# Block 0's v projection split over two layers, its weights staged through ScalarE, and work moved around at the borders of layers

**Trace summary.** The page is one execution under the profiler, slowest core; times in us unless marked ns, Lnnn a source line. Parts: engine busy times, 40 slices in busy tenths (PEclk is TensorE's granted clock), DMA queues, the critical chain, the costliest instruction groups (busy, mean ns, idle before and its releaser), DMA issues.

```text
span 1525.7 us, 32210 instructions; the slowest of 8 cores (1516.0 to 1525.7 us)
## 1 busy us (share of the span) xinstructions
PE 1491.5 (98%) x11538; PEld 1056.4 (69%) x11538; DVE 924.1 (61%) x2006; ACT 528.9 (35%) x1008; POOL 115.8 (8%) x188
## 2 busy tenths in 40 slices
PE   7999999999998999998999999999999999999998
PEld 3346888884445778787467777778747777778853
DVE  4779676755588566664357656565445755566434
ACT  4345657434233333331134333333104423333211
POOL 1000101011231000000010000000011000000000
PEclk9899999999999999999999999999999999999999
DMA  8973977895857687698476768769748578878742
GB/s 283 286 223 114 247 182 222 189 219 185 210 170 180 159 181 184 157 223 197 153 187 201 179 148 200 177 154 231 201 159 222 172 182 156 186 164 183 196 124 97
DMA packets 183930, 285.44 MB, mean 187 GB/s; under 512 B 121440, under 2 KB 121568, under 8 KB 182752
## 3 DMA queue, kind: packets, MB, share of 16 engines
q1 hardware_dynamic: 162560, 203.68, 50.2%
q0 software_dynamic: 21216, 79.70, 22.8%
HBM read 246.65 MB, written 37.75 MB: 186 GB/s over the span
## 4 chain that ended last, share of the span: by engine, by line
PE 91%; DVE 3%; DMA 2%; issue 2%; ACT 1%; DVEq 0%; POOL 0%; SPq 0%; ACTq 0%; POOLq 0%
PE ps L913 50%; PE ps L961 13%; PE ps L807 7%; PE ps L784 6%; PE ps L748 6%; PE ps L982 4%; PE ps L819 3%; PE ps L836 2%; PE ps L856 2%; DMA ringP<-wp 1%; DMA xn<-xr 1%; DVE tbuf L1412 0%; DMA xb<-x 0%; DVE tbuf L1410 0%; DVE h L1439 0%
## 5 line engine op out<-in xcount | busy, mean ns | idle before, releaser
L913 PE MATMUL ps<-h,ringF 128*128 128x256 f16 x6400 | 722.7, 274 | 4.1 <-DVE ringF L1328 3.9
L913 PEld LDWEIGHTS ps<-h,ringF 128*128 128x128 fp8e4 x6400 | 623.0, 98 | 101.5 <-issue 16.1
L1109 ACT ACTIVATE P<-T,mng 128x384 f16<-128x384 f32 (+2 forms) x256 | 149.5, 585 | 158.4 <-DVE mng L1522 142.2
L961 PE MATMUL ps<-ringF,h 128*128 128x512 fp8e4 x800 | 178.2, 379 | 0.0
L1522 DVE CUSTOM_DVE_ANT_0 T<-ps,mask 128x384 f32<-128x384 f32 (+2 forms) x256 | 124.6, 527 | 36.7 <-PE ps L836 36.7
L961 PEld LDWEIGHTS ps<-ringF,h 128*128 128x128 f16 x800 | 78.3, 98 | 93.7
L748 PE MATMUL ps<-xn,ringF 128*128 128x512 f16 x512 | 114.7, 382 | 1.4 <-ACT xn L1054 1.4
L1500 DVE TENSOR_TENSOR s<-s,ps 128x512 f32<-128x512 f32 x56 | 38.2, 686 | 122.7 <-PE ps L913 83.4
L807 PE MATMUL ps<-xn,ringP 128*128 128x512 f16 x384 | 93.1, 386 | 6.2 <-DVE qT L1400 3.7
L748 PEld LDWEIGHTS ps<-xn,ringF 128*128 128x128 fp8e4 x512 | 50.4, 99 | 62.8 <-issue 3.5
L1504 DVE TENSOR_TENSOR s<-s,ps 128x512 f32<-128x512 f32 x56 | 38.4, 686 | 91.2 <-PE ps L913 66.4
(11 more groups left out here) (138 smaller groups left out, 1531.1 us busy)
## 6 DMA issues: line engine op xcount, KB each, us to landing
ringF<-k SPq DMA_DIRECT2D x130, 512.0 KB, 5.1
ringF<-w1s SPq DMA_DIRECT2D x96, 512.0 KB, 4.7
ringP<-wp POOLq DMA_DIRECT2D x56, 512.0 KB, 10.0
ringF<-w0s SPq DMA_DIRECT2D x24, 512.0 KB, 6.3
ringF<-w2s SPq DMA_DIRECT2D x24, 512.0 KB, 4.3
stage<-wp POOLq DMA_DIRECT2D x8, 1024.0 KB, 10.3
w1s<-ringF POOLq DMA_DIRECT2D x16, 512.0 KB, 4.7
ob<-x POOLq DMA_DIRECT2D x32, 256.0 KB, 6.3
```

The source lines that it names most:

```text
L913: ins = e.matmul(ps[bk][:, fc * 256:fc * 256 + 256], w[:, col:col + 128], a[:, kc * 256:kc * 256 + 256], start=fresh and fc == 0 and kc == ...
L961: ins = e.matmul(ps[bk][:], a[:, kc * 256 + c * 128:kc * 256 + c * 128 + 128], w[:, kc % 8 * 512:kc % 8 * 512 + 512], start=fresh and kc = ...
L1109: e.activation(dst, src, AF.Exp, bias=mng[:, col:col + 1], scale=-1.0, accum_out=sums[:, col:col + 1]).then_inc(a_exp, 1)
```

**Old kernel.**

| | before |
|---|---|
| time, median of 3 | 1526.36 us (1525.47 to 1792.79) |
| profiled execution | 1527.22 us, span of its slowest core 1525.7 us (cores 1516.0 to 1525.7) |
| TensorE matmuls | 1491.5 us busy, 98% of the span |
| VectorE | 924.1 us, 61% |
| ScalarE | 528.9 us, 35% |
| GpSimd | 115.8 us, 8% |
| DMA | 285.44 MB, mean 187 GB/s |
| q/k units of eight matmuls (L807), 48 of them | 93.1 us, so 1.94 us each |
| layer 2 products of 32 matmuls (L913, `ringF`), 200 of them | 722.7 us, so 3.61 us each |

**Reference program.**

```python
xn = layernorm(x)                        # (8, 2048, 1024), over the last axis
q, k, v = split_heads(xn @ in_proj_w.T)  # 16 heads of 64
q, k = rope(q), rope(k)
scores = (q @ k.T) * 64 ** -0.5          # causal, a window of 250 keys
s = merge_heads(softmax(scores) @ v) @ out_proj_w.T
w = lambda kb: where(kb, 1.0, -1.0)      # kb: boolean kernels
h = relu(s0 * (concat([xn, -xn]) @ w(k0))) * 2     # k0 (2048, 4096): layer 1
h = relu(s1 * (h @ w(k1))) * 2                     # k1 (4096, 4096): layer 2
g = silu(s2 * (h @ w(k2)))                         # k2 (4096, 1024): layer 3
out = x + s * g
```

**Patch.**

- Block 0: v's first two weight tiles go through the staging buffers and a ScalarE cast, in one sequence with the q/k tiles (`STAGED`, `CASTS`); v's last two tiles are loaded by the casting queue into free parts of `h2` once the last q/k unit is done. Four v units move from layer 1 to steps 5, 8, 11 and 14 of layer 2, and the other four to the end of layer 1.
- Beginning: ScalarE runs one Ln before anything waits for it; the order of statistics, normalization and evictions changes; one group of six warming matmuls goes.
- End of block 0's layer 1: the last q unit uses another bank, the last k's rope goes into layer 2, and one ScalarE cast comes before the layer 2 loop.
- Block 1: the weight sums `d_sums(7)` leave the end of layer 1 for steps 0, 1 and 3 of layer 2.
- Blocks 2 and 3: layer 2's first product stands ahead of the first scores.
- `LN_SLOT` has other steps in blocks 0 to 2.

```diff
@@ -32,14 +32,16 @@
 TSUM = {5: 0, 6: 1, 7: 2, 4: 3}
-LN_SLOT = {0: [5, 19, 33, 47], 1: [36, 41, 46, 51], 2: [36, 41, 46, 51], 3: []}
+LN_SLOT = {0: [12, 24, 36, 47], 1: [35, 40, 44, 49], 2: [35, 40, 44, 49], 3: []}
 WO_TILE = [0, 2, 3, 1]
...
 OUT_TILE = [(0, 0), (1, 0), (2, 1), (3, 1), (2, 0), (3, 0), (0, 1), (1, 1)]
-ROUNDS0 = ([["f"] * 4, ["f"] * 4 + ["q", "k"]] + [["f", "f", "q", "f", "f", "k", "v"]] * 6 + [["q", "v", "v", "k"]])
+ROUNDS0 = [r.split() for r in ("f f f f", "f f f f q k", "f f q f f k", "f f q f f k", "f f q f f k",
+                               "f f q f f k v", "f f q f f k v", "f f q f f k v", "q v k")]
 ROUNDS = [r.split() for r in ("f f f f", "f f f f", "f f f f", "f f v f f v", "f f v f f q", "f f k f f",
                               "f f f f", "f f f f", "v")]
-CASTS = {1: [0, 1], 2: [2], 3: [3], 4: [4], 5: [5, 6], 6: [7]}
+STAGED = [("qk", 0), ("qk", 1), ("qk", 2), ("qk", 3), ("qk", 4), ("v", 0), ("v", 1), ("qk", 5), ("qk", 6), ("qk", 7)]
+CASTS = {(1, 3): 0, (2, 1): 1, (2, 4): 2, (3, 3): 3, (4, 3): 4, (5, 1): 5, (5, 3): 6, (5, 4): 7, (6, 3): 8, (7, 3): 9}
 FIRST_IN_B = {0: 8, 1: 1, 2: 1, 3: 1}
@@ -58,7 +60,7 @@
         return 5 + vn % 2
-    return 7 if qn == 15 else 3 + qn % 2
+    return {14: 2, 15: 7}.get(qn, 3 + qn % 2)
 
@@ -123,6 +125,7 @@
     xr0 = at("xr0", [128, 1024], F16, s1[0], 0)
+    wv0 = [at(f"wv0_{i}", [128, n], BF16, h2, off) for i, (n, off) in enumerate([(2048, 12288), (1024, 6144), (1024, 22528)])]
     first = [at(f"first{i}", [128, 4096], U8, h2, off) for i, off in enumerate([18432, 26624, 2048])]
@@ -154,6 +157,7 @@
     s_stage = [sem(f"dma_stage{i}") for i in range(2)]
+    s_wv0 = sem("dma_v_weights_second_half")
     s_dst = [sem(f"dma_D_store{i}") for i in range(4)]
@@ -318,9 +322,9 @@
     for b in range(NB):
-        order = [("v", j) for j in range(4)]
+        order = []
         if b:
-            order += [("qk", j) for j in range(8)]
+            order = [("v", j) for j in range(4)] + [("qk", j) for j in range(8)]
         for kind, j in order + [("wo", j) for j in range(4)]:
@@ -559,10 +563,11 @@
                 src = dwp.ap()[wp_row(kind, j)]
-                if b == 0 and kind == "qk":
-                    if j >= 2:
-                        e.wait_ge(a_cast, j - 1)
-                    e.dma_start(stage[j % 2][:], src).then_inc(s_stage[j % 2], 16)
+                if b == 0:
+                    n = STAGED.index((kind, j))
+                    if n >= 2:
+                        e.wait_ge(a_cast, n - 1)
+                    e.dma_start(stage[n % 2][:], src).then_inc(s_stage[n % 2], 16)
                     return
@@ -617,19 +622,14 @@
             e.wait_ge(v_xn, 4)
-            load_p(0, "qk", 0)
+            load_p(0, *STAGED[0])
             e.wait_ge(v_d0, 1)
-            load_p(0, "qk", 1)
-            load_p(0, "qk", 2)
-            e.wait_ge(v_d0, 3)
-            load_p(0, "v", 0)
-            load_p(0, "v", 1)
-            for j in range(3, 6):
-                load_p(0, "qk", j)
-            load_p(0, "v", 2)
-            load_p(0, "v", 3)
-            for j in range(6, 8):
-                load_p(0, "qk", j)
+            for kind, j in STAGED[1:]:
+                load_p(0, kind, j)
+            e.wait_ge(p_qk, 16)
+            e.dma_start(wv0[0][:], dwp.ap()[wp_row("v", 2)]).then_inc(s_wv0, 16)
+            for i in range(2):
+                e.dma_start(wv0[1 + i][:], dwp.ap()[wp_row("v", 3)][:, i * 1024:(i + 1) * 1024]).then_inc(s_wv0, 16)
             load_x(4)
@@ -793,8 +793,8 @@
             def wait_p(b, kind, j):
-                if b == 0 and kind == "qk":
-                    e.wait_ge(a_cast, j + 1)
+                if b == 0 and kind != "wo":
+                    e.wait_ge(a_cast, STAGED.index((kind, j)) + 1)
                 else:
@@ -812,12 +812,20 @@
                 wait_bank(bk)
-                wait_p(b, "v", 2 * half)
-                wait_p(b, "v", 2 * half + 1)
+                if b == 0 and half:
+                    e.wait_ge(s_wv0, 16 * 3)
+                else:
+                    wait_p(b, "v", 2 * half)
+                    wait_p(b, "v", 2 * half + 1)
                 for kc in range(8):
-                    w = ringP[wp_tile(b, "v", 2 * half + kc // 4)][:].bitcast(BF16)
-                    ins = e.matmul(ps[bk][:], xn[:, kc * 512 + tt * 128:kc * 512 + tt * 128 + 128],
-                                   w[:, kc % 4 * 512:kc % 4 * 512 + 512], start=kc == 0, stop=kc == 7)
+                    if b == 0 and half:
+                        w = wv0[0][:, kc * 512:kc * 512 + 512] if kc < 4 else \
+                            wv0[1 + (kc - 4) // 2][:, kc % 2 * 512:kc % 2 * 512 + 512]
+                    else:
+                        w = ringP[wp_tile(b, "v", 2 * half + kc // 4)][:].bitcast(BF16)
+                        w = w[:, kc % 4 * 512:kc % 4 * 512 + 512]
+                    ins = e.matmul(ps[bk][:], xn[:, kc * 512 + tt * 128:kc * 512 + tt * 128 + 128], w,
+                                   start=kc == 0, stop=kc == 7)
                 ins.then_inc(p_v, 1)
@@ -989,7 +997,7 @@
                 ln_transposes(t)
-                if t < 3:
+                if t < 2:
                     warm(6)
@@ -1024,15 +1032,18 @@
                     g, pos = divmod(t, 7)
+                    if b in SEVEN and t == 0:
+                        product(b, 0, 1)
                     if t % 3 == 0 and t // 3 < 16:
...
                         qk_unit(b, *qk_in_b(b, t), 7)
-                    if b and t in V_IN_B:
+                    if t in V_IN_B:
                         v_unit(b, V_IN_B[t], 5)
-                    product(b, g, F1_ORDER[pos])
+                    if t or b not in SEVEN:
+                        product(b, g, F1_ORDER[pos])
                 for k in range(14):
@@ -1053,11 +1064,13 @@
 
-            def cast(j):
-                e.wait_ge(s_stage[j % 2], 16 * (j // 2 + 1))
-                if j >= 4:
+            def cast(n):
+                kind, j = STAGED[n]
+                e.wait_ge(s_stage[n % 2], 16 * (n // 2 + 1))
+                if kind == "qk" and j >= 4:
                     e.wait_ge(p_qk, 2 * (j - 4) + 2)
-                e.copy(wqk0[j % 4][:], stage[j % 2][:]).then_inc(a_cast, 1)
+                dst = wqk0[j % 4][:] if kind == "qk" else ringP[j][:].bitcast(BF16)
+                e.copy(dst, stage[n % 2][:]).then_inc(a_cast, 1)
 
@@ -1172,13 +1185,15 @@
             e.wait_ge(g_set, 3)
+            e.activation(rec[:, 0:1], eps[:], AF.Ln)
             ln_inv(0)
...
             ln_inv(2)
+            ln_evict(1)
             ln_inv(3)
-            for t in range(1, 4):
-                ln_evict(t)
+            ln_evict(2)
+            ln_evict(3)
             e.wait_ge(v_scal, 1)
@@ -1200,9 +1215,8 @@
                                 u += 1
-                                if b == 0 and u == 4:
-                                    for j in CASTS.get(g, []):
-                                        cast(j)
+                                if b == 0 and (g, u) in CASTS:
+                                    cast(CASTS[g, u])
                             else:
@@ -1212,6 +1226,7 @@
                     t_cast(0, 4, 0)
+                    t_cast(0, 4, 1)
                 for t in range(57):
@@ -1221,14 +1236,15 @@
                         av_evict(b, (t - 10) // 6)
-                    if b and t in V_IN_B:
+                    if t in V_IN_B:
                         v_evict(b, V_IN_B[t], 5)
...
                         if pos == 0:
-                            t_cast(g, 4, 1)
+                            if g:
+                                t_cast(g, 4, 1)
                         elif g + 1 < 8:
@@ -1345,9 +1361,9 @@
                     if g == 0:
-                        e.wait_ge(a_cast, 8)
+                        e.wait_ge(a_cast, len(STAGED))
                     if g == 1:
-                        e.wait_ge(p_v, 8)
+                        e.wait_ge(p_v, 4)
                     elif g >= 2:
@@ -1399,19 +1415,23 @@
 
-            def d_sums(g):
-
-                ring_wait(e, ("d", 1, g))
-                if g >= 2:
-                    e.wait_ge(s_dt[g % 2], 16 * (g // 2))
+            def d_sums(g, parts=(0, 1, 2)):
+
+                if 0 in parts:
+                    ring_wait(e, ("d", 1, g))
+                    if g >= 2:
+                        e.wait_ge(s_dt[g % 2], 16 * (g // 2))
                 d = ring_tile(("d", 1, g))[:].bitcast(F8).rearrange("p (h f k c) -> p h f k c", h=2, f=2, k=2)
...
                 out = tbuf[g % 2][:].bitcast(F8).rearrange("p (i f c) -> p i f c", i=4, f=2)
-                mark(e.tensor_tensor(out[:, 0], b12, b11, op=ALU.subtract, saturate=False))
-                settle()
-                mark(e.tensor_tensor(out[:, 1], b22, out[:, 0], op=ALU.subtract, saturate=False))
-                settle()
-                e.tensor_tensor(out[:, 3], b21, out[:, 1], op=ALU.subtract, saturate=False).then_inc(v_dt, 1)
+                if 0 in parts:
```

(24 more changed lines are left out.)

**Estimate beforehand.** TensorE, busy 98% of the span, was taken to bound the kernel, so only its waits and the lower clock after them could be won: 6 + 1 - 2 + 0 + 5 + 4 + 2 = 16 us, about 1510 us, range 1502 to 1520 us.

**After the run.** The kernel now needs 0.55% more time.

| | before | after |
|---|---|---|
| median | 1527.62 us | 1537.29 us |
| ratio to before | | 1.0055, 95% interval 1.0041 to 1.0068 |
| mean of the eight cores' spans | 1520.0 us | 1523.4 us |
| mean of the slowest core's span | 1525.5 us | 1533.7 us |

Forecast were 1510 us; the kernel became slower by about half a per cent. The last two lines (means of five executions of each kernel, those of the kernel before run later) show that this has two parts: the cores are 3.4 us longer on average, and the slowest one stands 10.3 us above that average instead of 5.5 us.

A forecast was written before the change was run, and what follows sets the result against it.

The forecast's parts named there:

- End of block 1's layer 2: Product waits 3.9 us for the late weight conversion and runs slowly; normalization two steps earlier puts this in slack: 4 us won.
- path to the slower side: ScalarE's casts wait for loads, TensorE stalls and its clock falls, v's second half comes late in layer 2: about 1532 us.
- Early block 0: Waits for ScalarE's first cast and v's weights: 6 us won, 1 us from earlier beginning, 2 us back for later casts.
- End of block 0's layer 1: VectorE is full there; one v unit fewer lets TensorE arrive sooner at the same VectorE work: nothing counted.
- Start of block 1's layer 2: The q unit waits 3.7 us for VectorE, then runs slowly; moving the last weight sums behind it wins 5 us.
- Blocks 2 and 3: Layer 2's first product hides both 0.9 us waits of the scores: 2 us won.

**Why the prediction was wrong.**

The prediction was 1510 us, 16 us won; the kernel took 1537 us, a ratio of 1.0055.

**The main cause.** The change gives other steps to the normalization of the next block's tokens, and loads in the GpSimd queue that depend on it were not moved with it. In block 0 the load of the next x tile waits for the first normalization, now at step 14 instead of 7; the queue stood still 35.5 us at this load, ahead of stores of weight sums, and through SyncE (13.7 us) and VectorE (9.7 us) TensorE waited 3.4 to 6.7 us on cores 4 to 7. In blocks 1 and 2 the load of the second x tile stood behind two weight loads that wait for a later step than the normalization, the statistics of that tile stood one step earlier than before, and TensorE waited 0.8 to 4.3 us each time. With the order of these loads alone changed (in block 0 the loads of x one group of stores later, in blocks 1 and 2 the load of x ahead of the two weight loads), and all else of the change kept, the kernel took 1512.2 us, 0.9896 of before; it is called the kernel with the queue edits below. With block 0's new steps alone in the kernel before it took 1538.0 us, 1.0072. The changed kernel with x's loads later in block 0 alone took 1523.0 us, 0.9971, and with the old steps in blocks 1 and 2 alone 1524.5 us, 0.9987.

**The step that failed.** For the end of block 1's layer 2, where TensorE waited 3.9 us behind VectorE, the prediction said that with the normalization two steps earlier this "falls in a stretch with slack: 4 us". It read the change of steps in blocks 1 and 2 only for the wait that it would take away, and that of block 0 not at all. It never asked what else is released by the normalization, and what stands behind that in its queue: the sum has no term for it. What this left out cost the average core of the changed kernel 8.4 us in block 0's layer 2 and 3.9 and 3.5 us in layer 2 of blocks 1 and 2, against the kernel with the queue edits. In the code the answer was there: the load of x waits for the normalization, stores stand behind the load, and loads of k1 wait for the stores. Its path to the slower side named v's loads and ScalarE's casts; both were cleared: with v's loads and units in place and only x's loads moved, block 0's layer 2 took 217.4 us, which is the 210.6 us of before and 6.9 us for v's four units, and layer 1, which has the casts, became shorter. That its 1532 us came near the measured time is chance.

**Early block 0, forecast 6 + 1 - 2 = 5 us: right.** The first matmuls of layer 1 begin 1.2 us earlier and layer 1 takes 4.1 us less beside the 6.9 us that moved (means of eight cores, in the kernel with the queue edits): 5.3 us. The wait for v's weights is gone, and ScalarE's casts cost two waits of 1.0 us (one of 2.7 us before) and one or two more of 0.5 to 2.5 us.

**End of block 0's layer 1, forecast 0: about right.** Waits of 1.4 us for VectorE and 1.8 us for ScalarE became one of 3.7 us for VectorE, which still sets this end. The matmuls behind it often ran at the lower clock (32 took 5.32 us on one core), which they did not before. That falls into layer 2 and not into the 5.3 us above; even so layer 2, at 217.3 us, is no longer than the 210.6 us of before and v's 6.9 us.

**Start of block 1's layer 2, forecast 5 us: somewhat too much.** The wait of 3.7 us (at 481 us, 11 us after the layer's first product) became 1.5 us and the slow clock behind it went. In the kernel with the queue edits this layer takes 242.2 us instead of 246.7 us, 4.5 us won. Of these, 0.7 us belong to the end of the layer (next point), so the start won about 3.8 us.

**End of block 1's layer 2, forecast 4 us: mis-sized, apart from what it set off.** The wait of 3.9 us was there on one core of eight, the slowest of the profile, and the next slowest cores ended 1.1 us sooner without it. With the lower clock behind it it cost that core 5.6 us, which is 0.7 us on the average core, and in that execution its end could not win more than the 1.1 us to the next core. Such a wait can also widen the spread: with the queue edits the slowest core stands 3.0 us above the mean of the cores, before 5.5 us. How much of this is due to that one wait was not measured.

**Blocks 2 and 3, forecast 2 us: too small.** The product ahead of the scores won 2.5 us in each (layers 1 and 2 together 302.3 us instead of 304.8 us in each block), 5.0 us together: beside the wait of 0.9 us for VectorE it took away one of 1.0 us of the q unit for ScalarE just behind it, and on some cores a lower clock of the matmuls that followed (64 in 8.28 us instead of 7.2).

These gains add up to 14.8 us on the average core of the profiled executions (13.0 us in the mean over more executions, and 15.5 us on the slowest core). So the sum of 16 us was nearly right for what it counted, in part by luck, since 3 us too much at the end of block 1 and 3 us too little in blocks 2 and 3 cancel. What was missing was the loss. The waits behind it end with the landing of a DMA and differ from core to core, and the slowest of eight stood 10.3 us above the mean instead of 5.5 us.

**How the queue passes a wait on.** The Trainium skill, "DMA: Bandwidth & Descriptors", section "Anatomy of one DMA — SWDGE (gpsimd) path", says that a DMA's semaphore wait happens on the issuing sequencer before dispatch and not in the DMA engines. The trace agrees: when the load ahead of them had waited 35.5 us, five stores of finished sums left in a row, 0.5 us apart. The same holds on VectorE: a combination whose product had ended at about 194.5 us ran at 204.2 us, behind an instruction that waited for its DMA. "TensorE: Matmul & The Clock Gate", section "Architectural detail: the array is 16× 32×32, not 1× 128×128", of the Trainium skill calls that engine's queue a strict FIFO; the trace agrees.

**What to carry to other kernels.**

When an instruction moves to another step, list all that waits for its semaphore, on every queue, and then all that stands behind those waiters; the moved instruction's own path says little. A load issued from a queue that also carries stores should stand where its wait is already over, and when the step of its releaser moves, the load has to move too. Count a wait that only the slowest core has as worth no more than the distance to the other cores, and judge a change by all cores, since waits that depend on DMA landing times also widen the spread that the slowest core is taken from.

**What was not expected of the hardware.**

After a wait of a few us TensorE often ran at the lower of its two clock levels for a while. 32 matmuls took 5.32 us after a wait of 3.68 us, against 3.61 us in the mean, and sixteen took 3.57 us after one of 7.59 us. After one of 2.39 us 96 took 10.64 us, so nothing was lost. The length of the wait alone does not tell the cost: after the same wait of 3.69 us at the start of block 0's layer 2, in the same execution of the kernel with the queue edits, 32 matmuls took 3.65 us on core 0 and 6.53 us on core 5, where the granted clock was 0.54 from 118 to 124 us. So a wait cost between nothing and 2.9 us beyond itself; what decides between these was not found.

When two weight loads of 1 MB of f32 each were issued 1.2 us ahead of a 512 KB load of x on the same queue, x landed 12.7 us after its own issue; when x was issued ahead of them, it was there within the 11.9 us until it was needed. What the order of data on the DMA engines alone is worth was not measured.
